# Single loads of expert numbers on TensorE, later second biases, and casts of the activations on VectorE

### Which function is being tuned?

```python
# layer 0, on xt of 8192 tokens, D = 128, H = 512, weights from the router
h = gelu(einsum("end,edh->enh", xe, W1) + b1[:, None, :])
y = einsum("enh,ehd->end", h, W2) + b2[:, None, :]
out = (weights[:, :, None] * sel).sum(axis=1)      # sel: y of the two chosen experts
...
# layer 1, H = 256, the two chosen experts have weight 1
h = gelu(einsum("td,edh->teh", xf, W1) + b1[None])
y = einsum("teh,ehd->ted", h, W2) + b2[None]
out = einsum("ted,te->td", y, mf)                  # mf: mask of the two chosen experts
```

### What was edited?

TensorE no longer loads the expert numbers of five groups (ten numbers in layer 1) at the head of a loop turn. It loads one number at a time, two groups ahead, between the second and the third product of a chunk of `up`. The second bias, which was added behind the first product of `up`'s first bank and opened the result bank, is added during `up`'s last bank; the result bank is opened by the first product of `down`, and the wait for `result` moves there. In layer 1 ScalarE no longer computes a second gelu of 128x256 into `hhi`: VectorE casts all 512 columns of the first bank (layer 0 keeps ScalarE's second gelu). The table is laid out as four numbers per group in place of four separate lists.

```diff
--- before.py
+++ after.py
@@ -310,7 +310,7 @@
         def chosen(eng, l, n, regs):
 
             own = regs[0:(1 + l)]
-            eng.load(own, tab[l][0:1, bass.ds(n * 2 + QN, 1 + l)])
+            eng.load(own, tab[l][0:1, bass.ds(n * 4 + 1, 1 + l)])
             return [eng.snap(r, min_val=0, max_val=E - 1 - l) + s for s, r in enumerate(own)]
 
         def chunks(l, m, es):
@@ -327,7 +327,7 @@
 
             at = NE[l] * CAP
             if e < NE[l]:
-                at = eng.value_load(tab[l][0:1, 3 * QN + e:3 * QN + e + 1], min_val=0, max_val=NE[l] * CAP)
+                at = eng.value_load(tab[l][0:1, 4 * e + 3:4 * e + 4], min_val=0, max_val=NE[l] * CAP)
             return eng.dma_start(slots[l][bass.ds(at, GS[l]), :].rearrange("(p h) r -> p (h r)", p=P),
                                  padr[l][:, :].bitcast(U32))
 
@@ -435,7 +435,7 @@
 
                 S = M[l]
                 wait_alone(sp, (S["up"], BANKS[l] * (n - 3)))
-                at = sp.value_load(tab[l][0:1, bass.ds(n, 1)], min_val=0, max_val=NE[l] * CAP)
+                at = sp.value_load(tab[l][0:1, bass.ds(n * 4, 1)], min_val=0, max_val=NE[l] * CAP)
                 sp.dma_start_transpose(xg[k][:, 0:2 * GS[l]].rearrange("p (c s) -> p c s", c=2),
                                        slots[l].bitcast(F16)[bass.ds(at, GS[l]), 0:2 * D]).then_inc(S[f"ld{k}"], 16)
 
@@ -706,13 +706,11 @@
                         wait_alone(act, (S["lo"], at - 3), (S["up"], at + 1))
                         for c, e, own in chunks(l, m, es):
                             bias = bx[l][:, bass.ds(e * NC[l] + own, 1)]
-                            first = bias if c == 0 else first
                             last = nc.scalar.activation(place(l, hbuf(q), c), place(l, bank(q), c), ACT.Gelu, bias=bias, scale=1.0 / WS)
                         last.then_inc(S["gelu"], 1)
-                        if m == 0:
+                        if l == 0 and m == 0:
                             wait_alone(act, (S["y"], n - 1))
-                            nc.scalar.activation(hhi[k4 % 2][:, 0:GS[l]], bank(q)[:, 0:GS[l]], ACT.Gelu, bias=first, scale=1.0 / WS
-                                                 ).then_inc(S["hi"], 1)
+                            nc.scalar.activation(hhi[k4 % 2][:, 0:N], bank(q), ACT.Gelu, bias=bias, scale=1.0 / WS).then_inc(S["hi"], 1)
 
                 act.wait_ge(R[l]["tab"], 1)
                 act.wait_ge(s_q, 2)
@@ -941,43 +939,35 @@
 
                 g = GS[l]
 
-                def up(n, k4, m, es, between=None):
+                def up(n, k4, m, es, beside=None):
                     q = (BANKS[l] * k4 + m) % 4
                     if m == 0:
                         pe.wait_ge(S[f"ld{k4}"], rounds(n, k4) * 16 + 16)
                     wait(pe, S["gelu"], BANKS[l] * n + m - 3)
-                    if m == 0:
-                        wait(pe, S["hi"], n - l)
-                    for s, (c, e, own) in enumerate(chunks(l, m, es)):
+                    if l == 0 and m == 0:
+                        wait(pe, S["hi"], n)
+                    for i, (c, e, own) in enumerate(chunks(l, m, es)):
                         wh, wl = weight(l, e, own, 0, 0), weight(l, e, own, 0, 1)
                         o = place(l, bank(q), c)
                         nc.tensor.matmul(o, wh, xg[k4][:, 0:g], start=True, stop=False)
-                        if between:
-                            between(s)
                         nc.tensor.matmul(o, wh, xg[k4][:, g:2 * g], start=False, stop=False)
+                        if beside:
+                            beside(m, i)
                         last = nc.tensor.matmul(o, wl, xg[k4][:, 0:g], start=False, stop=True)
                     last.then_inc(S["up"], 1)
 
-                def second_bias(n, k4, es):
-
-                    def one(s):
-                        if s == 0:
-                            wait(pe, S["yr"], n - 1)
-                        b2 = b2w[l][:, bass.ds(es[s] * D, D)].rearrange("p (o d) -> p o d", o=1).to_broadcast([33, g // P, D])
-                        nc.tensor.matmul(v3(bank(4 + k4 % 2)[:, 0:g], D), ones33[:, :], b2, start=(s == 0), stop=False)
-
-                    return one
-
                 def down(n, k4, m, es):
                     k = k4 % 2
+                    if m == 0:
+                        wait(pe, S["yr"], n - 1)
                     pe.wait_ge(S["lo"], BANKS[l] * n + m + 1)
-                    if m == 0:
+                    if l == 0 and m == 0:
                         pe.wait_ge(S["hi"], n + 1)
                     for c, e, own in chunks(l, m, es):
                         for h in range(g // P):
                             at = c * g + h * P
                             o = bank(4 + k)[:, h * D:(h + 1) * D]
-                            nc.tensor.matmul(o, hhi[k][:, at:at + P], weight(l, e, own, 1, 0), start=False, stop=False)
+                            nc.tensor.matmul(o, hhi[k][:, at:at + P], weight(l, e, own, 1, 0), start=(m == 0 and own == 0 and h == 0), stop=False)
                             nc.tensor.matmul(o, hhi[k][:, at:at + P], weight(l, e, own, 1, 1), start=False, stop=False)
                             last = nc.tensor.matmul(o, hlo[k][:, at:at + P], weight(l, e, own, 1, 0), start=False,
                                                     stop=(c == 3 and h == g // P - 1))
@@ -988,46 +978,46 @@
                 pe.wait_ge(W_[l]["lo"], (E, 2 * E)[l])
                 pe.wait_ge(s_b2w, 1 + l)
                 pe.wait_ge(s_q, 2)
-                regs = [pe.alloc_register(f"expert{l}_{k}") for k in range(6 * (1 + l))]
-                known = {}
-
-                def look_up(n, count):
-
-                    wide = 1 + l
-                    eng_ap = tab[l][0:1, bass.ds(n * 2 + QN, 2 * count)].rearrange("p (q k) -> p q k", k=2)[:, :, 0:wide]
-                    pe.load(regs[0:wide * count], eng_ap)
-                    own = [pe.snap(r, min_val=0, max_val=E - 1 - l) for r in regs[0:wide * count]]
-                    known["from"], known["es"] = n, [[own[wide * q + s] + s for s in range(wide)] for q in range(count)]
-
-                def of(d):
-                    return known["es"][d]
-
-                look_up(0, 6)
+                regs = [[pe.alloc_register(f"expert{l}_{k}{s}") for s in range(1 + l)] for k in range(4)]
+
+                def look_up(n, k4, s):
+                    pe.load(regs[k4][s], tab[l][0:1, bass.ds(n * 4 + 1 + s, 1)])
+
+                def experts_of(k4):
+                    return [pe.snap(r, min_val=0, max_val=E - 1 - l) + s for s, r in enumerate(regs[k4])]
+
+                def second_bias(k4, e, stop=False):
+                    b2 = b2w[l][:, bass.ds(e * D, D)].rearrange("p (o d) -> p o d", o=1).to_broadcast([33, g // P, D])
+                    return nc.tensor.matmul(v3(bank(4 + k4 % 2)[:, 0:g], D), ones33[:, :], b2, start=False, stop=stop)
+
+                for n in range(2):
+                    for s in range(1 + l):
+                        look_up(n, n, s)
+                es = experts_of(0)
                 for m in range(BANKS[l]):
-                    up(0, 0, m, of(0))
-
-                def body(n, k4, d):
-                    now, then = of(d), of(d + 1)
-                    bias = second_bias(n, k4, now)
+                    up(0, 0, m, es)
+
+                def body(n, k4):
+                    now, then = experts_of(k4), experts_of((k4 + 1) % 4)
+
+                    def beside(m, i):
+                        if m == BANKS[l] - 1 and i < 1 + l:
+                            second_bias(k4, now[i])
+                        if i == 0 and m < 1 + l and not (isinstance(n, int) and n + 2 == NQS[l]):
+                            look_up(n + 2, (k4 + 2) % 4, m)
+
                     for m in range(BANKS[l]):
-                        up(n + 1, (k4 + 1) % 4, m, then, bias if m == 0 else None)
+                        up(n + 1, (k4 + 1) % 4, m, then, beside)
                         down(n, k4, m, now)
 
-                for n in range(5):
-                    body(n, n % 4, n)
-                turns = (NQS[l] - 7) // 4
-                with pe.Fori(1, 1 + turns) as i:
-                    look_up(4 * i + 1, 5)
-                    for d in range(4):
-                        body(4 * i + 1 + d, (1 + d) % 4, d)
+                groups(pe, l, body)
                 n = NQS[l] - 1
-                look_up(n - 1, 2)
-                body(n - 1, (n - 1) % 4, 0)
-                bias = second_bias(n, n % 4, of(1))
-                for s in range(1 + l):
-                    bias(s)
+                es = experts_of(n % 4)
                 for m in range(BANKS[l]):
-                    down(n, n % 4, m, of(1))
+                    down(n, n % 4, m, es)
+                    if m == 0:
+                        for e in es:
+                            second_bias(n % 4, e)
 
             experts(0)
 
@@ -1328,10 +1318,8 @@
                         ch(last)
                 last.then_inc(R[l]["row"], 1)
```

(12 more changed lines are left out.)

### Where does the old version spend its time?

One profiled execution on the slowest core, in us unless ns is written; L12 is line 12 of the kernel. 1 busy time (PEld: TensorE's weight loads), 2 busy tenths in 40 slices (PEclk: granted clock), 3 DMA queues, 4 the chain that ended last, 5 costly groups with the idle time before them and its releaser, 6 DMA issues.

```text
span 1176.3 us, 26790 instructions
## 1 busy us (share of the span) xinstructions
PE 796.9 (68%) x6926; PEld 623.7 (53%) x6927; DVE 762.9 (65%) x2767; ACT 602.6 (51%) x1127; POOL 554.5 (47%) x536
## 2 busy tenths in 40 slices
PE   3276767366999999921667766665337687777775
PEld 2265656354666666621566666665226465555554
DVE  6898888744888888822578788866615445454544
ACT  3356455204555555512998889876014344343432
POOL 0016667771777676753123444433534434443434
PEclk9777787657999999965888897988559888898988
DMA  9723432136433343326344444311194322322221
GB/s 284 243 85 120 145 143 79 51 142 140 87 86 81 86 90 79 74 65 155 104 109 131 112 121 110 111 38 39 58 324 87 73 59 71 75 64 69 66 62 24
DMA packets 157961, 121.69 MB, mean 103 GB/s; under 512 B 105344, under 2 KB 121614, under 8 KB 157896
## 3 DMA queue, kind: packets, MB, share of 16 engines
q1 hardware_dynamic: 134920, 74.87, 23.5%
q0 software_dynamic: 21824, 43.85, 13.5%
q10 hardware_dynamic: 1152, 2.23, 0.5%
HBM read 61.23 MB, written 47.04 MB: 92 GB/s over the span
## 4 chain that ended last, share of the span: by engine, by line
PE 36%; DVE 21%; issue 19%; ACT 11%; POOL 6%; DMA 4%; ACTq 1%; DVEq 1%; SPq 1%; POOLq 0%
PE ps L957 6%; PE ps L954 5%; PE ps L958 5%; POOL slots L533 4%; PE ps L967 3%; PE ps L980 3%; PE ps L982 3%; PE ps L981 3%; ACT eb L710 3%; PE ps L860 2%; DMA xs<-ys 2%; DVE stage L1468 2%; ACT adjI L714 2%; DVE ix L1256 2%; DVE xr L1222 1%
## 5 line engine op out<-in xcount | busy, mean ns | idle before, releaser
L710 ACT ACTIVATE eb<-ps,cw 128x256 f32<-128x256 f32 (+1 forms) x392 | 205.9, 556 | 260.6 <-PE ps L958 245.8
L1430 DVE TENSOR_TENSOR adjF<-eb,adjI 128x512 f16<-128x512 f32 x274 | 190.0, 693 | 56.9 <-ACT adjI L714 48.2
L980 PE MATMUL ps<-wx,adjI 128*128 x1096 | 206.0, 224 | 0.7 <-DVE adjF L1430 0.7
L981 PE MATMUL ps<-wx,adjI 128*128 x1096 | 205.8, 224 | 0.0
L982 PE MATMUL ps<-wx,adjF 128*128 x1096 | 205.8, 224 | 0.0
L954 PE MATMUL ps<-rows,wx 128*128 128x256 f16 (+1 forms) x392 | 130.6, 333 | 79.9 <-issue 39.1
L957 PE MATMUL ps<-rows,wx 128*128 128x256 f16 (+1 forms) x392 | 131.1, 334 | 0.0
L958 PE MATMUL ps<-rows,wx 128*128 128x256 f16 (+1 forms) x392 | 129.8, 331 | 0.0
L1426 DVE CAST adjI<-eb 128x256 f16<-128x256 f32 x59 | 22.8, 386 | 157.9 <-ACT adjI L714 157.9
L980 PEld LDWEIGHTS ps<-wx,adjI 128*128 128x128 f16 x1096 | 110.6, 101 | 21.4 <-issue 1.2
L981 PEld LDWEIGHTS ps<-wx,adjI 128*128 128x128 f16 x1096 | 110.6, 101 | 20.1
(11 more groups left out here) (202 smaller groups left out, 1889.1 us busy)
## 6 DMA issues: line engine op xcount, KB each, us to landing
adjI<-in_adj_dram SPq DMA_DIRECT2D x32, 1024.0 KB, 5.2
xs<-ys POOLq DMA_DIRECT2D x32, 256.0 KB, 4.4
adjI<-slots SPq DMA_DIRECT2D x59, 130.0 KB, 2.3
slots<-padr POOLq DMA_DIRECT2D x16, 272.0 KB, 4.6
stage<-in_L_ffn_W_dram SPq DMA_DIRECT2D x3, 1024.0 KB, 9.9
slots<-padr SPq DMA_DIRECT2D x9, 288.0 KB, 2.4
slots<-padr ACTq DMA_DIRECT2D x8, 272.0 KB, 6.2
rows<-slots SPq DMA_TRANSPOSE x98, 3.1
```

The costliest lines, as they stand in the source:

```text
L710: last = nc.scalar.activation(place(l, hbuf(q), c), place(l, bank(q), c), ACT.Gelu, bias=bias, scale=1.0 / WS)
L980: nc.tensor.matmul(o, hhi[k][:, at:at + P], weight(l, e, own, 1, 0), start=False, stop=False)
L981: nc.tensor.matmul(o, hhi[k][:, at:at + P], weight(l, e, own, 1, 1), start=False, stop=False)
L1430: nc.vector.tensor_tensor(lo, hbuf(q), hi, ALU.subtract).then_inc(S["lo"], 1)
```

### How long did it take before?

| | before |
|---|---|
| median of 3 runs | 1179.22 us (1177.51 to 1186.19) |
| profiled execution, its own time | 1177.95 us |
| its span | 1176.3 us |
| PE busy | 796.9 us (68%) |
| VectorE busy | 762.9 us (65%) |
| ScalarE busy | 602.6 us (51%) |
| GpSimd busy | 554.5 us (47%) |
| gelu into fp32, L710 | x392, 205.9 us |
| cast of 128x256, L1426 | x59, mean 386 ns |
| cast of 128x512, L1429 | x176, mean 461 ns |
| 880 to 1176 us: PE busy, granted clock | 215.51 us of 296.00, 0.90 |
| 340 to 480 us: PE busy, granted clock | 134.09 us of 140.00, 1.00 |

### What did the forecast say?

TensorE was taken to order the second expert stage, where most of the gain lay. Removing 36 + 28 + 7 = 71 us, less about 24 us for single loads, was put at net about 50 us: 1128 us, range 1102 to 1156.

### Faster or slower?

The edit saved 6.0% of the run time.

| | before | after |
|---|---|---|
| median | 1178.76 us (4 runs) | 1108.84 us (1107.46 to 1111.53, 4 runs) |
| ratio, 95% interval | | 0.9397 (0.9353 to 0.9441) |
| span of the profiled execution | 1176.3 us | 1109.8 us |
| first expert stage, first product of `up` to the last result | 234.91 us | 225.02 us |
| second expert stage, first product of `up` to the last of `down` | 293.85 us | 235.94 us |

The kernel is 69.9 us faster. In the two traces, whose spans differ by 66.5 us, 57.9 us are in the second expert stage (4.98 us a group before, 4.00 after) and 9.9 us in the first; the rest of the program took the same time within 1.5 us.

A forecast was written before the change was run, and what follows sets the result against it.

The forecast's parts named there:

- 71 us removed: Both expert stages: 36 us of batched-load waits, 28 us of bank waits and 7 us in the first stage go.
- Single loads should mostly hide: Second expert stage, TensorE: 118 single loads, an estimated 0.2 us each not hidden, about 24 us set against the gain.
- The linear reading of three pauses: TensorE's loads of four, five and ten numbers: roughly 0.4 us a number, with about 1 us hidden behind queued products.
- The batched loads cost 36 us: Second expert stage, head of each four-group turn: loading ten numbers idles TensorE about 3 us, 36.5 us in twelve waits.
- The bank's wait, 28 us: Second expert stage: the first second-bias product waits for VectorE's reading of the result bank, 27.8 us; should vanish.
- The cast on VectorE: Chain ending the bank's wait: loses ScalarE's 0.47 us activation while VectorE's cast grows only by about 0.1 us.
- The first stage gives 7 us: First expert stage: the load of five numbers costs 0.95 us, about 7 us for its turns, removed.
- SyncE's two transfers a group: Expert stages: SyncE's two transfers for each group may begin to bind near 4 us.
- The strongest other side: Second stage: each load costs about 1 us uncovered, 118 us against 71 removed, 1225 us; slower by over 1% given 0.08.

### Why was the prediction right, and where it was off?

The prediction was 1128 us (1102 to 1156); the kernel took 1108.84 us. The direction and the places were right, the gain was 69.9 us where about 51 were forecast. (The forecast's terms, 71 us removed less 24 us for single loads, make 47.)

The main cause: in both expert stages TensorE sets the pace (after the change it is busy for 223.9 of the first stage's 225.0 us and for 218.5 of the second's 235.9), and the change took pauses out of its stream, and with the longest of them the stretches of lower clock behind them. Put back one at a time in the changed kernel, the parts cost in the second stage: the batched loads 18.1 us, the early second bias with its wait 29.0 us, ScalarE's second gelu with its two waits on TensorE 12.2 us. Their sum, 59.3 us, is the 57.9 us by which that stage shrank, within 1.4 us. The first stage gave 9.9 us more, and the single loads alone, on the kernel before, bring 9.4 us of that. The parts are not independent, though: on the kernel before the single loads alone bring 24.5 us in the second stage and not 18.1, as they also cut the visible waits for the result bank from 29.7 us to 13.7.

- *Single loads should mostly hide, at an estimated 0.2 us each, 24 us in all.* In the second stage this was too small. With TensorE's loads left out past the first four groups, a turn of four groups in the loop took 13.28 us in place of 15.96: 0.34 us for each of eight loads. In the unrolled groups ahead of the loop it was 0.13 us, and an estimate from both is 36 us. That the whole stage shrank by only 25.0 us without the loads (210.92 against 235.94 us), close to the forecast's 24, is luck: SyncE's queue then set the pace. In the first stage, whose products have twice the columns, the loads cost nothing (225.72 us without, 225.02 with). The linear reading of three pauses (0.81, 0.95 and 3.00 us for four, five and ten numbers) did not carry this: the line through five and ten gives 0.54 us for four, the profile puts the first two pauses down to ScalarE's gelu, and by the line a single load was free. The Trainium skill (Perfetto Trace Analysis, Sequencer Loop) says that an engine's sequencer pushes engine instructions into a queue and executes control instructions itself. That the first stage takes as long with its loads as without agrees with that.

- *The batched loads cost 36 us.* This term was too small as well. With them put back in the changed kernel, a turn of four groups took 17.36 us, while groups of it without a pause and at full clock took 3.29 us each. So a turn loses 4.2 us, and 13 turns about 55 us (an estimate from this turn): 33.1 us of idle time before the head of a turn, and about 22 us behind it. There the granted clock fell from 1.00 to 0.50 after each pause, and 48.5 us of that stage stand at half, against 3.2 in the changed kernel. The prediction counted the pauses but not the slower products behind them. Both mis-sized terms pull opposite ways: 55 less 36 is near the 18.1 us by which the stage grew, where 12 were forecast.

- *The bank's wait, 28 us, should vanish when the bias moves later.* It did: no wait is left before the second bias, and with the early bias put back alone 29.0 us return, 21.3 us of them visible as waits for VectorE to read the result.

- *The cast on VectorE helps only by shortening the chain to that wait.* This is the step that failed. With ScalarE's second gelu put back alone the second stage was 12.2 us longer, though the bias was late and waited for nothing. Two waits a group added to TensorE's stream in its place, on events long past, cost 12.2 us as well. So the part's gain lies on TensorE, in two waits fewer per group. All of it is in the loop, where a turn of four groups grew from 15.96 us to 16.86 and 16.88: about 0.12 us a wait, with the arithmetic of the value that it compares with. The prediction gave this part no time of its own.

- *The first stage gives 7 us.* It gave 9.9.

- *SyncE's two transfers a group may bind near 4 us a group.* They bind a little lower. In the changed kernel, at 4.00 us a group, the chain that ended last runs on TensorE alone from 925 to 1095 us. With TensorE's loads left out it lies on SyncE's queue from 925 to 1048 us, at about 3.64 us a group. So of the estimated 36 us that the single loads still cost, about 11 cannot be had unless SyncE's part gets shorter too.

- *The strongest other side, a fixed trip of about 1 us for each load, uncovered.* It fell: 0.34 us in the loop of the second stage, nothing in the first.

### What carries over to other kernels?

When one engine sets the pace, its control work is on the path: read scalars one at a time, ahead of need, between its longest operations. Count the waits in that engine's loop, the satisfied ones too; moving work to another engine can pay because a wait goes with it. Put a wait for a shared bank as late as the first product that truly needs the bank. And when leaving something out shows its price, look at which engine sets the pace then: the whole stage gives less than the price if another one takes over.

### What did the runs show of the hardware?

- Two waits a group that were satisfied long before cost TensorE about 0.12 us each in the loop (16.88 us against 15.96 for four groups), and next to nothing in the unrolled groups ahead of it (14.20 us against 14.14).
- The same single load was free behind products of 512 columns and cost 0.34 us in the loop among products of 128 and 256 columns. The Trainium skill (Runtime: NRT & Kernel Launch, Instruction fetch mechanics) states about 200 ns a register for `TENSOR_LOAD`, which the same page (The launch sequence) lists as register loads from HBM. The loads here are from SBUF, and 0.34 us is only what was left uncovered of each, so no run here tests that figure.
- After each of 13 pauses of 2.3 to 2.7 us TensorE's granted clock fell to half (0.50 from 1019.4 to 1021.4 us, 1.00 from 1022.4). With the early second bias, whose waits are at most 0.7 us, the clock of the stage stayed at 0.99.
- "Busy" time of TensorE hid pauses: the same products took 203.29 us of it without loads and 218.46 us with them, at the same granted clock of 0.99.
